# Weight preparation moved to other slots of an expert's steps, and two pairs of experts written out in place of a loop

## The chip, the cores and the metric

The kernel runs on one core of a Trainium2 chip. The metric is the device time of one execution in microseconds; the profile is of one execution. Engines: TensorE (PE, with its weight loads as PEld), VectorE (DVE), ScalarE (ACT), GpSimd (POOL) and SyncE (SP), which only issues DMAs here.

## The reference, cut to what matters

Input `x` is 1 x 256 x 96 x 96, so 9216 tokens of 256 channels. A first layer (channel norm, a frequency filter, 1x1 convolutions, a gate) is not touched by the change. The second is a mixture of experts:

```python
B, L, D = h.shape            # tokens 9216, D 256
E = gate_w.shape[1]          # 8 experts, F 1024
C = max(1, math.ceil(CAPACITY_FACTOR * T / E))      # 1440 places each
logits = x @ gate_w + gate_b
probs = jax.nn.softmax(logits, axis=-1)
idx = jnp.argmax(probs, axis=-1)
prb = jnp.take_along_axis(probs, idx[:, None], axis=1)[:, 0]
one_hot = jax.nn.one_hot(idx, E, dtype=jnp.float32)
pos = (jnp.cumsum(one_hot, axis=0) * one_hot).sum(-1).astype(jnp.int32) - 1
kept = pos < C
buf = jnp.zeros((E, C, D)).at[idx, pos_safe].set(x, mode='drop')
hmid = jax.nn.relu(jnp.einsum('ecd,edf->ecf', buf, w1) + b1[:, None, :])
ybuf = jnp.einsum('ecf,efd->ecd', hmid, w2) + b2[:, None, :]
y_tok = ybuf[idx, jnp.minimum(pos, C - 1)] * (prb * kept)[:, None]
y = jnp.nan_to_num(y_tok.reshape(B, L, D), nan=0.0, posinf=1e4, neginf=-1e4)
```

The result is added to the tokens and written back by channels.

## The kernel before, in words

Up to about 384 us of the span the first layer, the gate and the scatter of token rows into `slot_rows` (8 x 1440 rows in device memory) run. From about 910 us the results are read back, added, transposed and stored. The expert part lies between.

**Steps and slots.** The 11520 places are worked off in 24 steps of 480. Three steps are one expert, six steps (`m` from 0 to 5) are one pair of experts, and there are four pairs. Each step has eight slots (`f` from 0 to 7), one for each 128 of the 1024 hidden units. A place in an expert is written (step in the expert, slot), so (1, 4) is its second step, slot 4; the third and fourth slots are 2 and 3.

**TensorE** issues in every slot `up` (L1375), six matmuls of 480 columns for this slot, and `down` (L1392), six for the slot three before. Six and not two, since x, h and both weight matrices are kept as a high and a low part in 16 bits. In slot 2, after `down` of the former step's slot 7, `turn_rows` transposes the next step's rows (8 transposes, L1359). In slot 3 the first `down` of the step writes banks 3 and 4 again, so it waits until the former sums were taken out: `y0_kept` by ScalarE (`keep_y0`, L680) and `y1_kept` by VectorE (`keep_y1`, L1125). In slots 4 and 6 `turn_y` (L1405) turns the former result, half of it each.

**ScalarE** in each slot: `hidden` (L670 and L671, the high part and the full value of relu), in slot 3 `keep_y0` ahead of it and the rounding of x (L654) behind it, in slots 4 and 6 `scale_y` (L691).

**VectorE** in each slot: `rest_h` (L1116, the low part of h), in slot 3 `keep_y1` ahead of it and `x_rest` behind it, in slots 5 and 7 `guard_y` (L1135 to L1143, five dependent operations for the nan_to_num).

**Weight work for the next expert** is spread over the same slots by hand-written lists, behind `hidden` or `rest_h` of its slot. Each engine works strictly in its written order:

- `PEAK_SLOTS`: eight reductions of |w| over 512 columns, four for w1 and four for w2 (VectorE, L1014).
- `BOUND_SLOTS`: two small products that spread the peaks over partitions (TensorE, L1305); each waits for its four peaks, and on `xe_lo`, as it writes a bank in which turned rows lie.
- `UNIT_SLOTS`: `units_w1`, `units_h`, `units_w2`, chains of one-column operations which make the scales (VectorE, L1026 to L1057).
- `W_SLOTS`: eight roundings to 16 bits, the high parts (ScalarE, L635); the first for each matrix waits for its scale.
- `LO_SLOTS`: the eight low parts (VectorE, L1067). `up` of slot 0 waits for the first four and the first `down` for all eight of the next expert.

SP reloads `w_raw[0]` after the fourth low part and `w_raw[1]` after the eighth; `load_rows` stands between them in its queue. POOL scatters results to `token_y` after each `guard_y`.

**Straight code and loop.** Pair 0 and pair 3 are written out. Pairs 1 and 2 are a loop of two turns on each of the five engines. There a semaphore's threshold is worked out from a register; `hold` adds an increment of `held` behind each such wait:

```python
def hold(eng, semaphore, n, held):
    eng.wait_ge(semaphore, n)
    if not isinstance(n, int):
        eng.sem_inc(held, 1)
```

Of the kernel before, what the change touches and what calls it, by code (L numbers as in the profile page):

```python
# [45 lines left out]
EXPERT_STEPS = CAP // STEP  # L46
# [64 lines left out]
def program(nc, x, wT, b_qv, gate_w, gate_b, w1, w2, b12T, fwd, inv, out):  # L111
    ctx = ExitStack()
    with ctx:
        def sem(name):
            return ctx.enter_context(nc.semaphore(name))
# [77 lines left out]
        PAIR = 2 * EXPERT_STEPS  # L193
# [100 lines left out]
        xe_lo = sem("xe_lo")  # L294
# [22 lines left out]

        W_PARTS = 4
        W_PART = KC * FF // W_PARTS
        PEAK_SLOTS = [(0, 0), (0, 1), (0, 2), (0, 4)] + [(0, 6), (1, 0), (1, 1), (1, 2)]  # L320
        BOUND_SLOTS = [(0, 6), (1, 4)]
        UNIT_SLOTS = [(0, 7), (1, 1), (1, 5)]
        UNITS = 11
        W_SLOTS = [(1, f) for f in (4, 5, 6, 7)] + [(2, f) for f in (0, 1, 2, 3)]
        LO_SLOTS = [(1, 5), (1, 6), (1, 7), (2, 0)] + [(2, 1), (2, 2), (2, 4), (2, 4)]
        Q1, P1, QH, RH, SH, Q2, P2, SY = range(8)
        PAIRS = E // 2
        WARM0, WARM1 = 14, 4
# [12 lines left out]
        @block.sync  # L341
        def _(sp):
            def load_x(k, m, over):
                if past(k, 2):
                    hold(sp, x_turned, k - 1, held)
                sp.dma_start(work_uc[m][:, :, :], x.rearrange("(u p) n -> p u n", p=P)[:, :, bass.ds(k * CHUNK, CHUNK)]
                             ).then_inc(x_loaded[m], 16)

            pipeline(sp, NCH, 2, [(0, load_x)])
            sp.dma_start(basis_f[:, :, :], fwd).then_inc(tables_loaded, 16)  # L350

            def load_basis(k, m, over):
                if past(k, 2):
                    hold(sp, waved, k - 1, held)
                sp.dma_start(basis_i[m], inv[:, bass.ds(k * CHUNK, CHUNK)]).then_inc(basis_loaded[m], 16)

            pipeline(sp, NCH, 2, [(0, load_basis)])

            def load_w1(e):
                if past(e, 1):  # L360
                    hold(sp, w_lo, (e - 1) * (2 * W_PARTS) + W_PARTS, held)
                sp.dma_start(w_raw[0][:, :].rearrange("p (u f) -> p u f", u=KC),
                             w1[bass.ds(e, 1), :, :].rearrange("e (u p) f -> p (e u) f", p=P)).then_inc(w1_loaded, 16)

            def load_w2(e):
                if past(e, 1):
                    hold(sp, w_lo, e * (2 * W_PARTS), held)
                sp.dma_start(w_raw[1][:, :].rearrange("p (u c) -> p u c", u=KF),
                             w2[bass.ds(e, 1), :, :].rearrange("e (u p) c -> p (e u) c", p=P)).then_inc(w2_loaded, 16)


            sp.wait_ge(v_done, CT)
            load_w1(0)
            sp.wait_ge(v_done, 2 * CT)
            load_w2(0)


            sp.wait_ge(placed, PLACED * NCH)
            sp.wait_ge(logits, NCH)
            for m in range(3):  # L380
                sp.wait_ge(scattered[m], 16 * CT * NCH // 3)

            def load_rows(s, m):
                if past(s, 3):
                    hold(sp, prob_done, s - 2, held)
                sp.dma_start(rows[m % 3][:, :, :],
                             slot_rows[bass.ds(s * STEP, STEP), :].rearrange("(j p) c -> p j c", p=SP_)
                             ).then_inc(rows_loaded[m % 3], 16)

            load_rows(0, 0)  # L390
            load_rows(1, 1)

            def pair(i, first, last):
                for m in range(PAIR):
                    if m % EXPERT_STEPS == 0 and not (last and m):
                        load_w1(i * 2 + m // EXPERT_STEPS + 1)
                    if not (last and m + 2 >= PAIR):
                        load_rows(i * PAIR + m + 2, m + 2)
                    if m % EXPERT_STEPS == 0 and not (last and m):
                        load_w2(i * 2 + m // EXPERT_STEPS + 1)  # L400

            pair(0, True, False)
            with sp.Fori(1, PAIRS - 1) as i:
                pair(i, False, False)
            pair(PAIRS - 1, False, True)


            for b in range(2):
                sp.wait_ge(y_out[b], 16 * SJ * STEPS // 2)

            def load_y(k, m, over):
                if past(k, 6):
                    hold(sp, summed, k - 5, held)
                sp.dma_start(y_in[m][:, :, :],
                             token_y[bass.ds(k * CHUNK, CHUNK), :].rearrange("(j p) c -> p j c", p=P)
                             ).then_inc(y_loaded[m], 16)

            pipeline(sp, NCH, 6, [(0, load_y)])
            for b in range(3):
                sp.wait_ge(stored[b], 16 * NCH // 3)  # L420
# [3 lines left out]
        def _(pool):  # L424
# [103 lines left out]
                    scatter_y(STEPS - 1, PAIR - 1)  # L528

            pair(0, True, False)  # L530
            with pool.Fori(1, PAIRS - 1) as i:
                pair(i, False, False)
            pair(PAIRS - 1, False, True)

# [2 lines left out]
        def _(act):  # L537
# [163 lines left out]
            def pair(i, first, last):  # L701
                for m in range(PAIR):
                    s = i * PAIR + m
                    for f in range(KF):
                        if f == 3 and not (first and m == 0):
                            keep_y0(i * PAIR + (m - 1), m - 1, i)
                        hidden(s, m, f, i)
                        if not (last and m >= EXPERT_STEPS) and (m % EXPERT_STEPS, f) in W_SLOTS:
                            round_w(i * 2 + m // EXPERT_STEPS + 1, (m // EXPERT_STEPS + 1) % 2,
                                    W_SLOTS.index((m % EXPERT_STEPS, f)))  # L710
                        if f == 3 and not (last and m == PAIR - 1):
                            x_rounded(i * PAIR + (m + 1), m + 1)
                        if f in (4, 6) and not (first and m == 0):
                            scale_y(i * PAIR + (m - 1), m - 1, (f - 4) // 2,
                                    i * (3 * SJ * 16) + SJ * 16 * ((m - 1) // 2))
                if last:
                    keep_y0(STEPS - 1, PAIR - 1, i)
                    for r in range(2):
                        scale_y(STEPS - 1, PAIR - 1, r, 16 * SJ * ((STEPS - 1) // 2))

            pair(0, True, False)
            with act.Fori(1, PAIRS - 1) as i:
                pair(i, False, False)
            pair(PAIRS - 1, False, True)

# [15 lines left out]
        def _(dve):  # L741
# [435 lines left out]
                        guard_y(STEPS - 1, PAIR - 1, r)  # L1177

            pair(0, True, False)
            with dve.Fori(1, PAIRS - 1) as i:  # L1180
                pair(i, False, False)
            pair(PAIRS - 1, False, True)

# [11 lines left out]
        def _(pe):  # L1195
# [225 lines left out]
            def pair(i, first, last):  # L1421
                for m in range(PAIR):
                    for f in range(KF):
                        up(i * PAIR + m, m, f, i)
                        if not (first and m == 0 and f < 3):
                            dm, df = divmod(m * KF + f - 3, KF)
                            down(i * PAIR + dm, dm, df, i)
                        if not (last and m >= EXPERT_STEPS) and (m % EXPERT_STEPS, f) in BOUND_SLOTS:
                            pe.wait_ge(xe_lo, i * PAIR + m + 2)
                            bound(i * 2 + m // EXPERT_STEPS + 1, BOUND_SLOTS.index((m % EXPERT_STEPS, f)))  # L1430
                        if f in (4, 6) and not (first and m == 0):
                            turn_y(i * PAIR + (m - 1), m - 1, (f - 4) // 2)
                        if f == 2 and not (last and m == PAIR - 1):
                            e = i * 2 + m // EXPERT_STEPS + 1
                            turn_rows(i * PAIR + (m + 1), m + 1, i * 32 + ((m + 1) // 3 + 1) * 16,
                                      (None, e * UNITS + 1, e * UNITS + 8)[0 if last and m >= EXPERT_STEPS
                                                                        else m % EXPERT_STEPS])
                if last:
                    for f in (KF - 3, KF - 2, KF - 1):
                        down(STEPS - 1, PAIR - 1, f, i)  # L1440
                    for r in range(2):
                        turn_y(STEPS - 1, PAIR - 1, r)

            pair(0, True, False)
            with pe.Fori(1, PAIRS - 1) as i:
                pair(i, False, False)
            pair(PAIRS - 1, False, True)

# [74 lines left out]
```

## Time and profile before

| | us |
|---|---|
| median of 3 runs | 969.73 |
| lowest and highest | 967.04, 969.97 |
| the profiled execution | 970.27 |
| its span | 968.5 |
| TensorE busy (matmul) | 845.3 (87%) |
| VectorE busy | 696.0 (72%) |
| ScalarE busy | 608.4 (63%) |
| GpSimd busy | 272.4 (28%) |
| load of `w_raw`, 1 MB, median from issue to landing | 5.8 |

The granted TensorE clock is 1.00 of full speed in the stretch 384 to 885 us, and 0.934 over the whole span. In the timelines a row is a start, a length, the engine, the line with its operation and tiles, how many were merged, and in brackets the idle time ahead of it and what ended it. Matmuls overlap in these rows, so the distance between two starts is what counts. Steps are counted from 0 and the `up` of slot 3 is the first `up` behind a row of L1359.

### The profile page before, as it was taken

Reading aid. Unit: us, or ns where it says so; the run is one execution under the profiler, and the core shown is the slowest. Engines: PE = TensorE matmul, PEld = TensorE weight load, DVE = VectorE, ACT = ScalarE, POOL = GpSimd, SP = SyncE. Lnnn points to the kernel's source line nnn. Section 1 sums busy time; section 2 is a strip of 40 time slices with the busy share of each in tenths; the row PEclk is TensorE's granted clock in tenths of the full one; section 3 lists DMA queues with packets and bytes.
Section 4 is the critical chain, followed back from the end, with each engine's and each line's share of the span. In section 5 each row is a group of like instructions: output and inputs, shape, how many; then the busy total and the mean of one; then the engine's idle time right before and its main releaser. Section 6 shows DMA issues by size and latency. Waiting matters only on the chain.

```text
span 968.5 us, 16322 instructions
## 1 busy us (share of the span) xinstructions
PE 845.3 (87%) x4958; PEld 558.4 (58%) x4958; DVE 696.0 (72%) x1577; ACT 608.4 (63%) x926; POOL 272.4 (28%) x294
## 2 busy tenths in 40 slices
PE   5555769999999968999999999999999999999364
PEld 4454638988888965555555545545555555554153
DVE  6997858988788862577776776766867777655553
ACT  5887846734444452686776766866867768766233
POOL 3344046621565651011121221111121222111300
PEclk9895969999999967999999999999999999999776
DMA  6459966401231116023051051230330511000199
GB/s 188 131 168 232 228 160 220 155 1 56 82 111 66 64 48 181 23 88 96 1 160 24 11 161 42 86 101 7 110 81 21 159 47 48 6 1 21 54 383 345
DMA packets 58539, 100.91 MB, mean 104 GB/s; under 512 B 6422, under 2 KB 37194, under 8 KB 58344
## 3 DMA queue, kind: packets, MB, share of 16 engines
q1 hardware_dynamic: 38936, 50.91, 17.9%
q0 software_dynamic: 13664, 38.93, 14.1%
q10 hardware_dynamic: 5872, 10.29, 2.8%
q8 instruction: 28, 0.46, 0.2%
q14 instruction: 39, 0.32, 0.1%
HBM read 51.76 MB, written 53.47 MB: 109 GB/s over the span
## 4 chain that ended last, share of the span: by engine, by line
PE 60%; DVE 11%; issue 7%; DMA 6%; ACT 6%; POOL 2%; DVEq 0%; ACTq 0%; POOLq 0%; SPq 0%
PE banks L1392 20%; PE banks L1375 20%; PE banks L1336 4%; PE banks L1275 3%; DMA out_dram<-planar 3%; PE banks L1405 2%; PE banks L1328 2%; PE banks L1202 2%; PE banks L1210 2%; DVE hi L883 2%; DMA slot_rows<-ut,slot 2%; DVE y L1125 2%; POOL slot_rows L506 1%; DVE peaks L1014 1%; ACT h L671 1%
## 5 line engine op out<-in xcount | busy, mean ns | idle before, releaser
L1392 PE MATMUL banks<-h_hl,w_hl 128*128 128x480 f16 x1152 | 264.2, 366 | 11.1 <-DVE y L1125 11.1
L1375 PE MATMUL banks<-x_hl,w_hl 128*128 128x480 f16 x1152 | 264.9, 367 | 0.0
L670 ACT ACTIVATE h_hl<-banks,b_here,units 128x480 f16<-128x480 f32 x192 | 144.1, 751 | 136.8 <-PE banks L1375 131.5
L517 POOL DMA_INDIRECT token_y<-y_rows,number x96 | 104.7, 1091 | 440.7 <-DVE y_rows L1143 421.6
L1116 DVE TENSOR_TENSOR h_hl<-h,h_hl 128x480 f16<-128x480 f32 x192 | 125.7, 655 | 136.6 <-ACT h L671 133.4
L1392 PEld LDWEIGHTS banks<-h_hl,w_hl 128*128 128x128 f16 x1152 | 111.2, 98 | 136.6 <-issue 19.4
L1375 PEld LDWEIGHTS banks<-x_hl,w_hl 128*128 128x128 f16 x1152 | 112.8, 98 | 106.9 <-issue 0.5
L671 ACT ACTIVATE h<-banks,b_here,units 128x480 f32<-128x480 f32 x192 | 142.6, 743 | 0.0
L506 POOL DMA_INDIRECT slot_rows<-ut,slot x72 | 79.1, 1098 | 83.3 <-DVE slot L1006 66.8
L1336 PE MATMUL banks<-wv,fc 128*128 128x256 f32 x288 | 75.9, 394 | 0.0
L1202 PE MATMUL banks<-ident,work 128*128 128x128 f32 x288 | 45.6, 311 | 20.6 <-DMA work<-in_x 7.8
L491 POOL TENSOR_TENSOR work<-work,ut 128x1024 f32<-128x1024 f32 x18 | 43.1, 2392 | 70.1 <-ACT ut L605 46.2
L1275 PE MATMUL banks<-wq_hl,hi 128*128 128x256 f32 x288 | 58.5, 295 | 1.6 <-DVE lo L885 1.6
L567 ACT ACTIVATE ut<-xt,shift,rstd 128x256 f32<-128x256 f32 x72 | 37.4, 590 | 35.6 <-DMA slot_rows<-ut,slot 30.2
L744 DVE BATCH_NORM_STATS2 bn<-xt 128x6 f32<-128x256 f32 (+1 forms) x144 | 54.6, 414 | 0.2
L1336 PEld LDWEIGHTS banks<-wv,fc 128*128 128x128 f32 x288 | 50.6, 195 | 5.1
L1210 PE MATMUL banks<-ident,total 128*128 128x128 f32 x144 | 28.0, 363 | 28.7 <-DVE total L1188 23.5
L1202 PEld LDWEIGHTS banks<-ident,work 128*128 128x128 f32 x288 | 37.9, 161 | 23.5 <-issue 20.6
L1210 PE MATMUL banks<-ident,work 128*128 128x128 f32 x144 | 23.7, 317 | 29.6 <-ACT work L567 25.0
L1275 PEld LDWEIGHTS banks<-wq_hl,hi 128*128 128x128 f32 x288 | 46.0, 193 | 5.5 <-issue 2.0
L1067 DVE SCALAR_TENSOR_TENSOR w_hl<-w_raw,units,w_hl 128x512 f16<-128x512 f32 x64 | 46.8, 747 | 0.2
L691 ACT ACTIVATE y_rows<-banks,prob 120x256 f32<-120x256 f32 x96 | 40.2, 471 | 10.5 <-PE banks L1405 8.0
(157 smaller groups left out, 1379.9 us busy)
## 6 DMA issues: line engine op xcount, KB each, us to landing
w_raw<-in_w SPq DMA_DIRECT2D x16, 1024.0 KB, 5.8
slot_rows<-ut POOLq DMA_DIRECT2D x8, 1590.0 KB, 26.5
rows<-slot_rows SPq DMA_DIRECT2D x24, 496.9 KB, 7.3
work<-in_x SPq DMA_DIRECT2D x18, 512.0 KB, 3.7
token_y<-ut POOLq DMA_DIRECT2D x6, 1536.0 KB, 7.1
y_in<-token_y SPq DMA_DIRECT2D x18, 512.0 KB, 11.5
out_dram<-planar ACTq DMA_DIRECT2D x18, 512.0 KB, 6.2
ut<-in_inv SPq DMA_DIRECT2D x18, 96.0 KB, 2.3
```

The source lines that it names most:

```text
L506: pool.indirect_dma_start(out=slot_rows[:, :], out_offset=bass.IndirectOffsetOnAxis(slot[m % 3][:, j:j + 1], 0), in_=ut[:, m % 3 * CT + j, ...
L517: pool.indirect_dma_start(out=token_y[:, :], out_offset=bass.IndirectOffsetOnAxis(number[m % PAIR][:, j:j + 1], 0), in_=y_rows[m % 2][:, j ...
L670: act.activation(h_hl[f % 4][:, 0, :], part, ACT.Relu, bias=bias, scale=unit)
L671: act.activation(h32[f % 2][:, :], part, ACT.Relu, bias=bias, scale=unit).then_inc(h_ready, 1)
L744: dve.bn_stats(bn6[:, j, :], xt[:, bass.ds(k * CT + j, 1), :].rearrange("p j c -> p (j c)")).then_inc(done, 1)
L1116: dve.tensor_tensor(part[:, 1, :], h32[f % 2][:, :], part[:, 0, :], ALU.subtract).then_inc(h_lo, 1)
L1202: last = pe.transpose(tokens_of(bank)[:, j, u * P:(u + 1) * P], src[:, u, j * P:(j + 1) * P], ident[:, :])
L1210: last = pe.transpose(banks[:, bank + u, j * P:(j + 1) * P], src(j)[:, u * P:(u + 1) * P], ident[:, :])
L1275: pe.matmul(out_tile, a[:, u, :], w[:, b, u, :], start=n == 0, stop=False)
L1336: pe.matmul(o, fc[:, u, bass.ds(k * CHUNK + j * P, P)], wv[:, u, :], start=u == 0, stop=False)
L1375: last = pe.matmul(o, w1_hl[b][:, wp, u, f * P:(f + 1) * P], x_hl[m % 2][:, xp, u, :], start=n == 0, stop=n == 5)
L1392: last = pe.matmul(banks[:, 3 + u, 0:STEP], w2_hl[b][:, wp, f, u * P:(u + 1) * P], part[:, hp, :], start=f == 0 and wp + hp == 0, stop=f = ...
```

## The change

Four of the lists get other places, with the bound products and scales to match; a slot may now hold two roundings, so ScalarE's lookup goes over all eight. The wait of the bound product asks for the x part of the step itself where it stands in slot 0. The loops over pairs 1 and 2 become plain Python loops, so that the instructions are written out, on SP, GpSimd, ScalarE, VectorE and TensorE.

```diff
-        PEAK_SLOTS = [(0, 0), (0, 1), (0, 2), (0, 4)] + [(0, 6), (1, 0), (1, 1), (1, 2)]
-        BOUND_SLOTS = [(0, 6), (1, 4)]
-        UNIT_SLOTS = [(0, 7), (1, 1), (1, 5)]
+        PEAK_SLOTS = [(0, 0), (0, 1), (0, 4), (0, 6)] + [(1, 0), (1, 1), (1, 4), (1, 4)]
+        BOUND_SLOTS = [(1, 0), (1, 6)]
+        UNIT_SLOTS = [(1, 0), (1, 1), (2, 0)]
         UNITS = 11
-        W_SLOTS = [(1, f) for f in (4, 5, 6, 7)] + [(2, f) for f in (0, 1, 2, 3)]
-        LO_SLOTS = [(1, 5), (1, 6), (1, 7), (2, 0)] + [(2, 1), (2, 2), (2, 4), (2, 4)]
+        W_SLOTS = [(1, 4), (1, 5), (1, 5), (1, 7)] + [(2, 1), (2, 1), (2, 5), (2, 5)]
+        LO_SLOTS = [(1, 6), (1, 6), (2, 0), (2, 1)] + [(2, 4), (2, 4), (2, 6), (2, 6)]
...
-            with sp.Fori(1, PAIRS - 1) as i:
+            for i in range(1, PAIRS - 1):
                 pair(i, False, False)
...
-                        if not (last and m >= EXPERT_STEPS) and (m % EXPERT_STEPS, f) in W_SLOTS:
-                            round_w(i * 2 + m // EXPERT_STEPS + 1, (m // EXPERT_STEPS + 1) % 2,
-                                    W_SLOTS.index((m % EXPERT_STEPS, f)))
+                        if not (last and m >= EXPERT_STEPS):
+                            for n in range(2 * W_PARTS):
+                                if W_SLOTS[n] == (m % EXPERT_STEPS, f):
+                                    round_w(i * 2 + m // EXPERT_STEPS + 1, (m // EXPERT_STEPS + 1) % 2, n)
...
-                            pe.wait_ge(xe_lo, i * PAIR + m + 2)
+                            pe.wait_ge(xe_lo, i * PAIR + m + (2 if f > 2 else 1))
```

The replacement of the loop stands five times, once for each engine.

## Rows read from the trace of the kernel before

**Rows 1.** The page's chain that ended last, share of the span by line.
```profile
PE banks L1392 20%; PE banks L1375 20%; PE banks L1336 4%; PE banks L1275 3%; DMA out_dram<-planar 3%; PE banks L1405 2%; PE banks L1328 2%; PE banks L1202 2%; PE banks L1210 2%; DVE hi L883 2%; DMA slot_rows<-ut,slot 2%; DVE y L1125 2%; POOL slot_rows L506 1%; DVE peaks L1014 1%; ACT h L671 1%
```

**Rows 2.** TensorE's waits, 384 to 910 us: us in total, times, longest.
```profile
PE banks L1392 <- DVE y L1125: 11.1, 21, 1.5
```

**Rows 3.** Timeline of steps without weight work (start, length, engine, line).
```profile
843.46 1.38 PE L1375 MATMUL banks<-x_hl,w_hl 128*128 128x480 f16 x6
...
861.35 1.38 PE L1375 MATMUL banks<-x_hl,w_hl 128*128 128x480 f16 x6
...
862.76 0.75 ACT L670 ACTIVATE h_hl<-banks,b_here,units 128x480 f16<-128x480 f32 x1 [1.04 <-PE banks L1375]
...
864.19 0.66 DVE L1116 TENSOR_TENSOR h_hl<-h,h_hl 128x480 f16<-128x480 f32 x1 [1.77 <-ACT h L671]
864.60 1.38 PE L1375 MATMUL banks<-x_hl,w_hl 128*128 128x480 f16 x6
864.76 0.77 DVE L1125 TENSOR_SCALAR y<-banks,units,b12s 128x480 f32<-128x480 f32 x1
865.82 1.38 PE L1392 MATMUL banks<-h_hl,w_hl 128*128 128x480 f16 x6
...
884.91 1.38 PE L1375 MATMUL banks<-x_hl,w_hl 128*128 128x480 f16 x6
```

**Rows 4.** Timeline of step 1, straight code, slots 3 and 4.
```profile
404.29 0.66 DVE L1116 TENSOR_TENSOR h_hl<-h,h_hl 128x480 f16<-128x480 f32 x1 [0.58 <-ACT h L671]
404.69 1.38 PE L1375 MATMUL banks<-x_hl,w_hl 128*128 128x480 f16 x6
404.86 0.68 DVE L1014 TENSOR_REDUCE peaks<-w_raw 128x1 f32<-128x512 f32 x1
405.46 0.77 DVE L1125 TENSOR_SCALAR y<-banks,units,b12s 128x480 f32<-128x480 f32 x1
...
406.38 1.38 PE L1392 MATMUL banks<-h_hl,w_hl 128*128 128x480 f16 x6 [0.30 <-DVE y L1125]
...
410.02 0.28 PE L1305 MATMUL banks<-peaks,ones 128*128 128x4 f32 x2
...
410.16 0.63 PE L1405 MATMUL banks<-ident,y 128*120 128x128 f32 x4
```

**Rows 5.** Timeline of step 2, VectorE at slot 3.
```profile
426.63 0.75 DVE L1067 SCALAR_TENSOR_TENSOR w_hl<-w_raw,units,w_hl 128x512 f16<-128x512 f32 x1
427.29 0.77 DVE L1125 TENSOR_SCALAR y<-banks,units,b12s 128x480 f32<-128x480 f32 x1
```

**Rows 6.** Timeline: a rounding and what follows, a scale, a guard and what follows.
```profile
410.29 0.72 ACT L635 ACTIVATE w_hl<-w_raw,units 128x512 f16<-128x512 f32 x1
...
410.90 0.83 ACT L691 ACTIVATE y_rows<-banks,prob 120x256 f32<-120x256 f32 x2
...
414.04 0.15 DVE L1051 TENSOR_REDUCE units<-banks 128x1 f32<-128x4 f32 x1
...
420.28 0.42 DVE L1135 TENSOR_SCALAR y_bad<-y_rows 120x512 int32<-120x512 f32 x1
...
422.88 0.64 DVE L1116 TENSOR_TENSOR h_hl<-h,h_hl 128x480 f16<-128x480 f32 x1
```

**Rows 7.** Timeline of step 6, the first in the loop.
```profile
513.32 1.38 PE L1375 MATMUL banks<-x_hl,w_hl 128*128 128x480 f16 x6
...
515.25 1.38 PE L1392 MATMUL banks<-h_hl,w_hl 128*128 128x480 f16 x6 [0.54 <-DVE y L1125]
```

**Rows 8.** Timeline around the loop's back edge.
```profile
643.78 0.66 DVE L1116 TENSOR_TENSOR h_hl<-h,h_hl 128x480 f16<-128x480 f32 x1 [2.52 <-issue]
...
648.18 1.38 PE L1392 MATMUL banks<-h_hl,w_hl 128*128 128x480 f16 x6 [1.49 <-DVE y L1125]
```

**Rows 9.** Instruction queues, 384 to 512 us: packets, MB, share of 16 engines.
```profile
q8 instruction: 5, 0.08, 0.3%
q14 instruction: 4, 0.03, 0.1%
```

More of the change, by code:

```diff
@@ L530, in _ @@
             pair(0, True, False)
-            with pool.Fori(1, PAIRS - 1) as i:
+            for i in range(1, PAIRS - 1):
                 pair(i, False, False)
@@ L721, in _ @@
             pair(0, True, False)
-            with act.Fori(1, PAIRS - 1) as i:
+            for i in range(1, PAIRS - 1):
                 pair(i, False, False)
@@ L1179, in _ @@
             pair(0, True, False)
-            with dve.Fori(1, PAIRS - 1) as i:
+            for i in range(1, PAIRS - 1):
                 pair(i, False, False)
@@ L1444, in _ @@
             pair(0, True, False)
-            with pe.Fori(1, PAIRS - 1) as i:
+            for i in range(1, PAIRS - 1):
                 pair(i, False, False)
```

## Prediction

> **What bounds the kernel now.** I read the chain of waits by line first: TensorE's up matmuls (L1375) and down matmuls (L1392) hold 20% of the span each, more than all else [rows 1]. The waits of TensorE in the expert part come next: it waits for one thing there, VectorE's `y` at L1125 (`keep_y1`), 21 times, 11.1 us in all [rows 2]. So the expert part runs at TensorE's rate, save one short stop in each step of 480 slots. Everything before and after this part keeps its code.
>
> How long a step is with no stop, two steps near the end show, in which no weight work is left: from one `up` of slot 3 at 843.46 to the next at 864.60 is 21.14 us, and the `down` behind it starts 1.22 us after its `up`, with no idle time [rows 3]. A bound product adds 0.14 us (410.02 to the transpose at 410.16) [rows 4]. The last step lacks the turning of rows, so the `up` at 884.91 comes only 20.31 us after 864.60: turning costs 0.83 us [rows 3].
>
> From the `up` at 404.69 (step 1) [rows 4] to that at 884.91 (step 23) there are 22 steps in 480.22 us. Without stops they would take 22 x 21.14 + 13 bound products x 0.14 - 0.83 = 466.07 us. The stops are 14.15 us. The wait view gives 11.1 because it counts only idle time behind the modelled end of the matmuls: the row at 406.38 says 0.30 idle, but the start is 1.69 us after the `up`, 0.47 more than 1.22 [rows 4].
>
> **Where one stop comes from.** In the clean step [rows 3], `up` of slot 2 starts at 861.35, ScalarE's `hidden` at +1.41, VectorE's `rest_h` at +2.84 (864.19), `keep_y1` at 864.76, 0.77 long, over at 865.53. In a stopped step the `down` follows the end of `keep_y1` by 0.15 us (405.46 + 0.77 = 406.23, `down` at 406.38 [rows 4]). So the clean step was ready at 865.68 for a start at 865.82: a margin of 0.14 us. A peak reduction put between `rest_h` and `keep_y1` delays the latter by 0.60 (404.86 to 405.46 [rows 4]); 0.60 - 0.14 = 0.46, the 0.47 found. A low-part operation there delays it by 0.66 (426.63 to 427.29 [rows 5]), which gives 0.52. Both fit.
>
> **Part 1, weight work out of slots 2 and 3.** Slot 2 holds such an operation on VectorE in all of the 20 steps 1 to 20: peak reductions in the first and second step of an expert, a low part in the third. The change moves them to slots 4 and 6. ScalarE's roundings leave slots 2 and 3 of the third step too. In straight code this takes away the whole stop: 0.47, 0.47 and 0.53 in turn. Over 20 steps that is about 7 x 0.53 + 13 x 0.47 = 9.8 us. I check what becomes late next, with the start of `up` of a slot as zero; a slot is 2.43 us, two `ups` and `downs` of 1.215.
>
> Second step of an expert, VectorE. `rest_h` of slot 4 at +2.84 and two peaks (1.2) end before slot 5's `rest_h`. `guard_y` in slot 5 takes 2.60 from its start to the next operation (420.28 to 422.88 [rows 6]); then slot 6 `rest_h` and two low parts (0.57 + 1.32), slot 7 `rest_h` and again 2.60. Counting forward from slot 3, the second `guard_y` ends 16.8 us after slot 3's `up`; slot 0 of the third step then has `rest_h`, and `units_w2`, four dependent operations of some 0.15 [rows 6], which has its reciprocal at about 17.9. ScalarE wants that scale for the first of two roundings in slot 1, whose `up` starts at 15.6; its two `hidden` operations end at 15.6 + 1.41 + 0.75 + 0.74 = 18.5, with overlap 18.3. It is there 0.4 us early.
>
> Third step, ScalarE. Two roundings in slot 1 cost 0.61 each from start to start (410.29 to 410.90 [rows 6]), so slot 2's `hidden` begins about 0.1 us late. That leaves about 0.04 of the margin of 0.14. By the full row of 0.72 each it would be 0.3 late and the stop 0.2. I take the overlapped value, because consecutive rows overlap so everywhere, and keep 7 x 0.2 = 1.4 us as the upper bound; below nothing it can't go, since TensorE has no time left to gain there.
>
> The bound products move to slot 0 and slot 6 of the second step, two slots behind the last peak each, as before; they need the older x only. `units_w1` in slot 0 ends its first operation near 18.0 after slot 3's `up` of the step before, and turning rows, which waits for it, begins at 20.3. The second matrix's low parts end in slot 6 in place of slot 4, 9 us ahead of the first `down` that reads them. SP's reload of `w_raw` follows them: the first by a slot, the second by two, with 18 us or more to its first reader against 5.8 us to landing (the table ahead). `load_rows` queues behind the second reload on SP; its rows are wanted almost two steps later. POOL's scatters follow `guard_y` and nobody waits for them here. I cost all this at nothing; if that cover fails, rows or weights come late by a part of 5.8 us in seven places.
>
> **Part 2, the middle pairs written out.** It removes register arithmetic and `held` increments before waits, 12 steps of it, on all engines, and one back edge. In the loop the stop is longer: `up` at 513.32 to `down` at 515.25 is 1.93, a stop of 0.71 against 0.47 in straight code [rows 7]. That is 0.24 x 12 = 2.9 us. At the back edge VectorE stood 2.52 us with nothing to wait for, and the `down` at 648.18 shows 1.49 idle where its neighbours show 0.54 to 0.62 [rows 8]: 0.95 us. TensorE itself ran through. In sum 9.8 + 2.9 + 0.95 = 13.7 from below, against the 14.15 counted from the spans; I take 14.1, as the spans miss no idle time, and the last step's stop (after 884.91, about 0.83 - 0.14 = 0.69) remains, since it has no weight work to lose.
>
> The profiled execution took 970.27 us about its span of 968.5; 970.27 - 14.1 = 956.2. The median of the runs is 969.73, 0.5 lower: 955.6. With 0.4 for small leftovers in the third steps, 956.0.
>
> One rule of the Trainium skill bears on part 2. The row first: instruction queues moved 5 + 4 packets in the straight first pair (384 to 512) [rows 9], where no step stopped longer than its weight work explains, while the back edge cost VectorE 2.52 us [rows 8]. "Runtime: NRT & Kernel Launch", section "Instruction fetch mechanics", says that straight code is streamed ahead in blocks, each crossing "mostly hidden", and that a taken branch outside the window fetches before it goes on. Taken alone, the branch half would have stopped TensorE too, some 2.5 us instead of 0.95, and the sum would be 15.7; the trace of TensorE shows 0.95. Its word "mostly" is the last rival below.
>
> **Rivals.**
> A. The work moved becomes the bound in the third step of each expert. Two roundings stand ahead of slot 2's `hidden`; if `units_w2` is 0.6 us later than worked out, the margin of 0.14 is gone and a stop of about 0.6 stands in 7 steps. For it: `guard_y` runs through VectorE's queue ahead of `units_w2`, and in the trace of before a `rest_h` of that place started only as `guard_y` let go of the engine, at 422.88 [rows 6]. Against it: then three low parts and `units_w2` preceded it, now two low parts. 955.6 + 7 x 0.6 = 959.8.
> B. Taking the work out does nothing for the stop (it moves to another short wait, say `rest_h` late behind what is packed into slots 4 and 6) and only the loop's share is gained: 969.73 - 3.8 = 965.9. Against it: the clean step of rows 3 runs without stop, with the same `guard_y` in slots 5 and 7.
> C. Slower: the written-out code is fetched late. Place: VectorE's and ScalarE's streams in pairs 1 and 2. Price: a packet not hidden costs TensorE what the back edge did, 0.95 us; at nine packets a pair, 18 x 0.95 = 17.1, so 955.6 + 17.1 = 972.7. It decides from about 15 exposed crossings, where it eats the 14.1. For it: the middle pairs' straight code doubles what is streamed without a loop. Against it: pair 0 and pair 3 are straight and showed none.
>
> **How the numbers follow.** Forecast (953.5 to 958.5) 0.78, A 0.13, B 0.05, C 0.04. The range 953 to 961 holds the forecast and A: down by the spread of the runs (967.04 to 969.97), up by the 1.4 and 4.2 us of the third step. A change under 0.3% (2.9 us) is about what can't be told from none. B lies 3.8 below the median and counts mostly as faster. Faster 0.94, same 0.03, slower 0.03.
>
> **What would show it.** Right: TensorE's waits for L1125 fall from 21 to about one, near the end; every step of pairs 0 to 3 takes 21.14 or 21.28; no gap of 2.5 us on VectorE or ScalarE between pairs; the loop's extra 0.24 gone. A shows as waits for L1125 in each third step only, with ScalarE's first rounding of slot 1 released by `units`. B shows as 20 waits of 0.3. C shows as idle time named "issue" on VectorE or ScalarE inside pairs 1 and 2. I am wrong if the time is over 961 or the steps still differ between pairs.

## The result and the profile after

The changed kernel takes 956.6 us (median of 4 runs, 953.64 to 957.44) against 969.57 us (967.04 to 969.97): a ratio of 0.9866, 95% interval 0.9839 to 0.9893. The profiled execution took 956.91 us with a span of 955.1. The forecast was 956.0.

The page after: engines' busy time, then the chain by engine and the head of the chain by line.

```profile
PE 845.8 (89%) x4958; PEld 562.9 (59%) x4958; DVE 696.1 (73%) x1577; ACT 607.1 (64%) x926; POOL 275.6 (29%) x294
...
PE 71%; DMA 6%; DVE 6%; issue 4%; ACT 3%; POOL 2%; ACTq 0%; DVEq 0%; POOLq 0%; SPq 0%
PE banks L1376 24%; PE banks L1393 24%; PE banks L1337 5%; PE banks L1276 3%; DMA out_dram<-planar 3%; PE banks L1406 2%; PE banks L1360 2%; PE banks L1329 2%; PE banks L1203 2%; PE banks L1211 2%; DVE hi L884 2%; DMA slot_rows<-ut,slot 2%; POOL slot_rows L506 1%; PE banks L1268 1%; ACT ut L567 1%
```

The work on tiles is the same to the instruction (the counts behind each x), TensorE's busy time within 0.5 us; the span is 13.4 us shorter. `up` and `down` (lines are one further on) go from 20% to 24% of the chain each, and VectorE's `y` has left it [rows 1]. TensorE's waits, 384 to 890 us, have the line of [rows 2] left once:

```profile
PE banks L1393 <- DVE y L1126: 0.5, 1, 0.5
```

Timeline after, third step of the first expert (step 2), from the end of `guard_y` in the step before to the `down` that used to stop (start, length, engine, line):

```profile
422.02 0.64 DVE L1117 TENSOR_TENSOR h_hl<-h,h_hl 128x480 f16<-128x480 f32 x1
...
422.58 0.15 DVE L1052 TENSOR_REDUCE units<-banks 128x1 f32<-128x4 f32 x1
...
422.95 0.16 DVE L1057 RECIPROCAL units<-units 128x1 f32<-128x1 f32 x1
...
423.29 1.38 PE L1376 MATMUL banks<-x_hl,w_hl 128*128 128x480 f16 x6
423.56 1.32 ACT L635 ACTIVATE w_hl<-w_raw,units 128x512 f16<-128x512 f32 x2
...
424.79 0.74 ACT L670 ACTIVATE h_hl<-banks,b_here,units 128x480 f16<-128x480 f32 x1
...
426.20 0.66 DVE L1117 TENSOR_TENSOR h_hl<-h,h_hl 128x480 f16<-128x480 f32 x1 [1.14 <-ACT h L671]
426.54 1.38 PE L1376 MATMUL banks<-x_hl,w_hl 128*128 128x480 f16 x6
426.78 0.77 DVE L1126 TENSOR_SCALAR y<-banks,units,b12s 128x480 f32<-128x480 f32 x1
427.76 1.38 PE L1393 MATMUL banks<-h_hl,w_hl 128*128 128x480 f16 x6
```

Where rows 5 had a low part between `rest_h` and `keep_y1`, `keep_y1` now follows at 426.78 and `down` starts 1.22 us after its `up`, with no bracket. And the windows (length, then busy time and count of each engine, granted clock, DMA share, GB/s): TensorE has no idle time at all in 487 us.

```profile
384.00:871.00 487.00, 487.00 (x2595) 259.05 (x2594) 355.56 (x708) 362.19 (x582) 98.74 (x88) 1.00 0.23 65
```

**The measure used from here on.** Runs of one kernel differ by 1 to 5 us. In the traces a like difference lies ahead of the expert part: the `up` of slot 3 of step 1 starts between 401.5 and 405.4 us on the chips first used, with equal code. The stretch from that `up` to the one of step 22 has none of this. It was 459.91 us before (864.60 - 404.69) and is 445.88 after (851.11 - 405.23): 14.03 us gone. The span shows 13.4, as the stretch began 0.54 us later (405.23 for 404.69) and the end, from the last step's `up` on, was 0.1 us longer; neither holds changed code. Called "the stretch" below, with 445.88 as its base.

### The profile page after: what moved, and what is told of

Its sections match the earlier page's. It is cut to its first block, busy times and chain, and to the rows that moved or that the text cites. A ratio compares the mean times of both kernels' runs of the same rounds, so it can differ in the third digit from the quotient of the medians.

```text
span 955.1 us, 15111 instructions
## 1 busy us (share of the span) xinstructions
PE 845.8 (89%) x4958; PEld 562.9 (59%) x4958; DVE 696.1 (73%) x1577; ACT 607.1 (64%) x926; POOL 275.6 (29%) x294
## 3 DMA queue, kind: packets, MB, share of 16 engines
q1 hardware_dynamic: 38936, 50.91, 17.9%
## 4 chain that ended last, share of the span: by engine, by line
PE 71%; DMA 6%; DVE 6%; issue 4%; ACT 3%; POOL 2%; ACTq 0%; DVEq 0%; POOLq 0%; SPq 0%
PE banks L1376 24%; PE banks L1393 24%; PE banks L1337 5%; PE banks L1276 3%; DMA out_dram<-planar 3%; PE banks L1406 2%; PE banks L1360 2%; PE banks L1329 2%; PE banks L1203 2%; PE banks L1211 2%; DVE hi L884 2%; DMA slot_rows<-ut,slot 2%; POOL slot_rows L506 1%; PE banks L1268 1%; ACT ut L567 1%
## 5 line engine op out<-in xcount | busy, mean ns | idle before, releaser
L517 POOL DMA_INDIRECT token_y<-y_rows,number x96 | 107.1, 1116 | 424.2 <-DVE y_rows L1144 402.4
L1211 PE MATMUL banks<-ident,total 128*128 128x128 f32 x144 | 30.3, 383 | 27.1 <-DVE total L1189 22.3
```

The lines of the kernel that those rows point to most:

```text
L517: pool.indirect_dma_start(out=token_y[:, :], out_offset=bass.IndirectOffsetOnAxis(number[m % PAIR][:, j:j + 1], 0), in_=y_rows[m % 2][:, j ...
L1211: last = pe.transpose(banks[:, bank + u, j * P:(j + 1) * P], src(j)[:, u * P:(u + 1) * P], ident[:, :])
```

## The experiments

The theory: TensorE stops in a step for as long as VectorE's `keep_y1` (or ScalarE's `keep_y0`) is later than a point 0.14 us after its natural one, and all that counts is what stands ahead of it in its engine's queue in slot 2; the loop makes each stop longer, and its back edge adds one.

### The two halves apart

`slots_only`: the changed kernel with the loops back (the same on all five engines).

```diff
-            for i in range(1, PAIRS - 1):
+            with dve.Fori(1, PAIRS - 1) as i:
```

> The new slot lists, with the loop over pairs 1 and 2 kept on all engines. My theory (a stop is the delay of VectorE's keep_y1 behind the weight operation of slot 2, less a margin of 0.14 us, and the loop adds 0.24 us to each stop): in straight code no stop but the last; in the loop 0.24 - 0.14, some 0.1 to 0.2 us in each of 12 steps, and about 0.95 more behind the back edge. That is 2.4 us more than the changed kernel, 959 us. Rival (register work in the loop makes most of the loop's stops, the slots little): 12 stops of about 0.7 stay, 965 us.

Measured: 962.74 us (961.94 to 966.79), ratio 0.9930 (0.9914 to 0.9947); stretch 454.78. In straight steps no stop. In the loop, by distance of starts, 0.14 or 0.15 us in first and second steps and 0.27 or 0.28 in third ones; the last is a little over what was expected. The back edge was the miss: one step of 28.06 us where the changed kernel has 21.27, so 6.8 us and not 0.95. That is pursued below.

`unroll_only`: the kernel before with the five loops written out.

> The old slot lists, with pairs 1 and 2 written out on all engines. Theory: stops of 0.47, 0.47 and 0.53 us in all 20 steps 1 to 20, the back edge's 0.95 gone: 9.8 us of stops left, 965.8 us. Rival (straight code is fetched late): idle time named issue on VectorE or ScalarE within the pairs, and 970 us or more.

Measured: 966.05 us (964.62 to 966.34), ratio 0.9965 (0.9953 to 0.9978); stretch 455.75. All 20 steps stop by 0.46 to 0.53 us, third ones the longest. Its waits of TensorE:

```profile
PE banks L1392 <- DVE y L1125: 7.0, 21, 0.5
```

Still 21 waits as in [rows 2], but the longest is 0.5 and not 1.5. No late fetch: VectorE and ScalarE run as in pair 0. So writing out took 4.16 us off the stretch, and the slots 9.87 (455.75 - 445.88) on top.

### Which engine's loop costs what

`old_act_loop` and `old_dve_loop`: as `unroll_only`, with one engine's loop kept.

> The old slot lists; only ScalarE keeps the loop, the other four engines are written out. Theory: the 0.24 us a step is ScalarE's, whose hidden starts 1.67 us after its up in the loop against 1.41 in straight code. Expected: stops of about 0.71 in pairs 1 and 2, little more than that at the back edge, since ScalarE alone catches up; 3.0 us over the kernel with the loops all written out, 968.8. Rival (VectorE's waits cost it): stops of 0.47 throughout, 965.8.

> The old slot lists; only VectorE keeps the loop. Theory: stops of 0.47 to 0.53 as in straight code in all steps, but the 2.5 us that VectorE stands at the back edge still reach TensorE, as hidden of slot 2 waits for rest_h of slot 0: one stop of about 1.5. In sum 1.0 us over the kernel with the loops all written out, 966.8. Rival: stops of 0.71 in pairs 1 and 2, 969.

Measured: ScalarE's loop 968.29 us, ratio 0.9994 (0.9983 to 1.0006), stretch 459.12, 3.37 over `unroll_only`, with stops of 0.74 to 0.81 in the 12 middle steps and nothing special at the edge. VectorE's loop 967.14 us, ratio 0.9972 (0.9962 to 0.9981), stretch 456.52, 0.77 over it, with stops as in straight code and one of 1.20 at the edge. The longer stops of the loop are ScalarE's; the back edge reaches TensorE through VectorE. Together these two are 4.14 of the 4.16 us, which leaves nothing for the loops of the other three engines. Whether it is the thresholds from registers or the increments of `held` that cost ScalarE its time was not taken apart. The edge came out at 0.73 where 1.0 was expected.

### The size of a stop

`peak_in_02` and `two_peaks_12`: the changed kernel with one peak back in slot 2 of first steps, and with two in slot 2 of second steps.

```diff
-        PEAK_SLOTS = [(0, 0), (0, 1), (0, 4), (0, 6)] + [(1, 0), (1, 1), (1, 4), (1, 4)]
+        PEAK_SLOTS = [(0, 0), (0, 1), (0, 2), (0, 6)] + [(1, 0), (1, 1), (1, 4), (1, 4)]
```

```diff
-        PEAK_SLOTS = [(0, 0), (0, 1), (0, 4), (0, 6)] + [(1, 0), (1, 1), (1, 4), (1, 4)]
+        PEAK_SLOTS = [(0, 0), (0, 1), (0, 4), (0, 6)] + [(1, 0), (1, 1), (1, 2), (1, 2)]
```

> The changed kernel with the third peak reduction of the first matrix back in slot 2 of the first step. Theory: stops of 0.46 us in steps 3, 6, ... 18 alone, six of them, 2.8 us, 959.4 us; all other steps without a stop.

> The changed kernel with the last two peak reductions of the second matrix in slot 2 of the second step in place of slot 4. Theory: keep_y1 is 2 x 0.60 late, less the margin of 0.14: a stop of 1.06 us in the 7 second steps 1, 4, ... 19 and none in others, 7.4 us, 964. Rival (the stop is not proportional to the work in slot 2, but a fixed cost of any work there): 0.46 a step, 959.8.

Measured, one run each: 957.9 us and 961.91 us, 1.5 and 2 us under what was expected. The stretches take the start of the run out and hit it: 448.66 (+2.78, six stops of 0.45 to 0.47) and 453.25 (+7.37, seven stops of 1.05 or 1.06), no stop in any other step. Timeline of `two_peaks_12`, step 1:

```profile
401.66 1.38 PE L1376 MATMUL banks<-x_hl,w_hl 128*128 128x480 f16 x6
401.83 1.27 DVE L1015 TENSOR_REDUCE peaks<-w_raw 128x1 f32<-128x512 f32 x2
403.02 0.77 DVE L1126 TENSOR_SCALAR y<-banks,units,b12s 128x480 f32<-128x480 f32 x1
...
403.93 1.38 PE L1393 MATMUL banks<-h_hl,w_hl 128*128 128x480 f16 x6 [0.89 <-DVE y L1126]
```

The two peaks hold `keep_y1` back by 1.19, and `down` is 2.27 after its `up`, 1.05 over 1.22. The stop is the work ahead less the margin, not a fixed cost.

### ScalarE's side

`round_in_22`: two roundings from slot 1 to slot 2 of third steps, ahead of `keep_y0`.

```diff
-        W_SLOTS = [(1, 4), (1, 5), (1, 5), (1, 7)] + [(2, 1), (2, 1), (2, 5), (2, 5)]
+        W_SLOTS = [(1, 4), (1, 5), (1, 5), (1, 7)] + [(2, 2), (2, 2), (2, 5), (2, 5)]
```

> The changed kernel with the two roundings of slot 1 of the third step put into slot 2, ahead of ScalarE's keep_y0. Theory: keep_y0 ends 2 x 0.61 later, 0.36 us past the point at which TensorE is ready, so the wait is for ScalarE's y (L680) in 7 third steps, 0.36 us each by distance of starts: 2.5 us, 959.1. Rival (only VectorE's keep_y1 counts): no stop, 956.6.

Measured: 959.54 us (one run), stretch 449.09 (+3.21), seven stops of 0.45 or 0.46 where 0.36 was expected, and the wait has another name. Timeline of its step 2:

```profile
424.93 1.33 ACT L635 ACTIVATE w_hl<-w_raw,units 128x512 f16<-128x512 f32 x2
...
425.48 1.38 PE L1376 MATMUL banks<-x_hl,w_hl 128*128 128x480 f16 x6
425.65 0.77 DVE L1126 TENSOR_SCALAR y<-banks,units,b12s 128x480 f32<-128x480 f32 x1
426.16 0.74 ACT L680 ACTIVATE y<-banks,b12s,units 128x480 f32<-128x480 f32 x1
...
427.16 1.38 PE L1393 MATMUL banks<-h_hl,w_hl 128*128 128x480 f16 x6 [0.30 <-ACT y L680]
```

`keep_y1` is long over; `down` starts 0.26 us after ScalarE's `y` ends (426.90). I had taken 0.15, VectorE's value of rows 4, and the difference of 0.11 makes up the 0.10 missing.

`late_scale` prices rival A: `units_w2` one slot later, in slot 1 of third steps.

```diff
-        UNIT_SLOTS = [(1, 0), (1, 1), (2, 0)]
+        UNIT_SLOTS = [(1, 0), (1, 1), (2, 1)]
```

> The changed kernel with units_w2 one slot later, in slot 1 of an expert's third step, where ScalarE's two roundings wait for its scale. It prices rival A. Theory: the scale comes about 19.6 us after slot 3's up of the second step, the roundings begin 1.3 us later than now, hidden of slot 2 starts 1.45 us late, and less the margin of 0.14 TensorE stops 1.3 us in each third step, 7 times: 9 us more than the changed kernel, 965.7. Rival (ScalarE has room there and catches up): no stop, 956.6.

Measured: 965.35 us (962.66 to 966.68), ratio 0.9954 (0.9934 to 0.9975); stretch 454.95 (+9.07), seven stops of 1.29 or 1.30. Timeline of its step 2:

```profile
422.78 0.16 DVE L1057 RECIPROCAL units<-units 128x1 f32<-128x1 f32 x1
...
423.04 1.34 ACT L635 ACTIVATE w_hl<-w_raw,units 128x512 f16<-128x512 f32 x2 [1.24 <-DVE units L1058]
...
424.28 0.73 ACT L670 ACTIVATE h_hl<-banks,b_here,units 128x480 f16<-128x480 f32 x1
```

Counted from slot 3's `up` of the step before (403.36 here, 405.23 in the changed kernel), the reciprocal is over 1.70 us later than in the changed kernel (19.58 against 17.88). The rounding starts 1.35 later (19.68 against 18.33), since it had some 0.4 to spare, and `hidden` of slot 2 starts 1.36 later. From there the lateness reaches TensorE, less what was left of the margin: 1.30. Rival A's mechanism is real; the changed kernel stays clear of it, with the reciprocal over at 423.11 and the rounding at 423.56.

### Order instead of place

`y1_before_weights`: the old slot lists, written out, with `keep_y1` ahead of the weight work of slot 2.

```diff
-                        if f == 3 and some:
-                            keep_y1(before, m - 1, i)
                         rest_h(s, m, f)
+                        if f == 2 and some:
+                            keep_y1(before, m - 1, i)
```

> The old slot lists, pairs written out, and VectorE's keep_y1 moved from the head of slot 3 to a place in slot 2 behind rest_h and ahead of the weight operation. All weight work stays in slots 2 and 3. Theory: order is all that matters, so the stops vanish as in the changed kernel, 956.6 us. Rival (the work in slots 2 and 3 overloads VectorE or ScalarE whatever the order): stops stay, 962 or more.

Measured: 958.11 us (957.62 to 958.84), ratio 0.9889 (0.9868 to 0.9910); stretch 447.22 (+1.34). No stop at any `down` of slot 3, with all weight work where it had been. So neither engine was overloaded; the order was the fault. The 1.34 us are mostly 0.17 us in each second step, at another place:

```profile
409.85 0.30 PEld L1305 LDWEIGHTS banks<-peaks,ones 128*128 128x128 f32 x2 [0.36 <-DVE x_hl L1102]
```

The bound product in slot 4 waits for `x_rest`, which slot 3's stop had covered in the kernel before. The changed kernel has this product in slot 6.

`y1_before_rest`: the changed kernel with `keep_y1` ahead of slot 2's `rest_h`.

```diff
-                        if f == 3 and some:
+                        if f == 2 and some:
                             keep_y1(before, m - 1, i)
                         rest_h(s, m, f)
```

> The changed kernel with keep_y1 ahead of rest_h of slot 2. Theory: it then starts when the down of the former step ends, about 0.6 us earlier; the stop of the last step (0.69 us, where no rows are turned) goes, nothing else changes: 0.7 us off TensorE's path, 955.9 us, too little for the clock of the whole run but plain in the trace. Rival: rest_h of slot 2 is late by 0.7 us and its down of slot 5 waits: a new stop.

Measured: 955.21 us (953.58 to 956.62), ratio 0.9866 (0.9842 to 0.9889). The last step's wait for L1126 is gone:

```profile
868.46 1.38 PE L1376 MATMUL banks<-x_hl,w_hl 128*128 128x480 f16 x6
868.66 0.78 DVE L1126 TENSOR_SCALAR y<-banks,units,b12s 128x480 f32<-128x480 f32 x1 [1.56 <-PE banks L1393]
...
869.74 1.38 PE L1393 MATMUL banks<-h_hl,w_hl 128*128 128x480 f16 x6
```

`down` starts 1.28 us after its `up` there, against 1.90 in the changed kernel (871.43 to 873.33). The stretch, which ends before that step, is 445.88, with no new stop. By the trace this is the best kernel of all, by 0.6 us; the runs can't tell it from the changed kernel.

### The back edge

`slots_only` had a back edge of 6.8 us. Its timeline there:

```profile
632.80 0.40 SPq L368 DMA_DIRECT2D w_raw<-in_w  x1
...
635.35 0.73 DVE L1144 COPY_PREDICATED y_rows<-y_bad,y_fix 120x512 f32<-120x512 int32 x1
...
641.93 0.66 DVE L1117 TENSOR_TENSOR h_hl<-h,h_hl 128x480 f16<-128x480 f32 x1 [5.84 <-issue]
...
645.75 2.56 PE L1393 MATMUL banks<-h_hl,w_hl 128*128 128x480 f16 x6 [4.26 <-DVE y L1126]
```

VectorE stands 5.84 us where it stood 2.52 [rows 8], right after SP has issued the 1 MB reload of the second matrix, which the new low-part slots have moved towards the edge. TensorE waits 4.26 us, and then runs slowly: six matmuls in 2.35 us (645.75 to 648.10) where 1.22 is usual. The windows say why: the granted clock is 0.50 of 2.4 GHz, so 1.2, for 646 to 650 us, after the idle stretch (0.81 for 640 to 646). The 6.8 us are thus two costs: a stop of 4.4 us, and 2.4 us for matmuls at the lower clock (the next six take 2.40, 648.10 to 650.50).

```profile
640.00:646.00 6.00, 1.74 (x10) 0.73 (x9) 3.67 (x6) 3.19 (x5) 0.00 (x0) 0.81 0.14 48
646.00:650.00 4.00, 4.00 (x11) 1.47 (x10) 2.12 (x5) 1.11 (x3) 0.00 (x0) 0.50 0.10 8
650.00:656.00 6.00, 6.00 (x31) 3.10 (x30) 1.94 (x4) 3.63 (x6) 0.00 (x0) 0.95 0.34 80
```

Two kernels tell whether the reload is the cause. `loop_reload_after` is `slots_only` with the reload held back past the edge; `before_reload_at_edge` is the kernel before with it pushed onto the edge.

```diff
                     if m % EXPERT_STEPS == 0 and not (last and m):
+                        if not (first and m == 0):
+                            hold(sp, h_lo, (i * PAIR + m) * KF + 3, held)
                         load_w2(i * 2 + m // EXPERT_STEPS + 1)
```

(in the second kernel `+ 0` in place of `+ 3`.)

> The new slot lists with the loop on all engines, and the reload of w_raw[1] held back until rest_h of slot 2 of an expert's first step, that is past the loop's back edge (in slots_only it was issued 3.3 us ahead of VectorE's last operation before the edge, and VectorE then stood 5.84 us). Theory M (the fetch of the loop's first instructions shares the DMA engines with the 1 MB reload and waits for it): VectorE stands about 2.5 us at the edge, as before, TensorE's stop there is near 1 us, in sum about 959 us. Rival N (the gap comes of the shorter lead that VectorE and ScalarE have there, or of chance): 5 to 6 us again, 962 to 963.

> The kernel before, with the reload of w_raw[1] held back by some 7 us, until rest_h of slot 7 of an expert's third step, so that at the loop's back edge it runs while VectorE and ScalarE fetch. Theory M: VectorE or ScalarE stands 5 us or more at the edge where it was 2.5 and 3.4, and TensorE's stop of 1.66 there becomes 3 to 6 us: 971 to 974 us. Rival N: no change, 969.5.

They ran on another chip, on which the kernel before took 976.69 us, so only ratios and the stretch compare (a straight step takes 21.13 to 21.31 us there too). `loop_reload_after`: 965.42 us, ratio 0.9889 (0.9872 to 0.9905) against 0.9930 of `slots_only`; stretch 448.55 against 454.78. VectorE's gap is 2.33 us, put down to ScalarE's `h`, and TensorE's stop at the edge 0.88, at a granted clock of 1.00:

```profile
643.38 0.66 DVE L1119 TENSOR_TENSOR h_hl<-h,h_hl 128x480 f16<-128x480 f32 x1 [2.33 <-ACT h L673]
...
647.20 1.38 PE L1395 MATMUL banks<-h_hl,w_hl 128*128 128x480 f16 x6 [0.72 <-DVE y L1128]
```

`before_reload_at_edge`: 983.22 us, ratio 1.0065 (1.0048 to 1.0082); stretch 465.60, 5.69 over the kernel before, 5.54 of it in the step of the edge (28.50 for 22.96):

```profile
646.92 0.40 SPq L368 DMA_DIRECT2D w_raw<-in_w  x1
...
654.76 0.66 DVE L1118 TENSOR_TENSOR h_hl<-h,h_hl 128x480 f16<-128x480 f32 x1 [5.39 <-issue]
...
659.17 2.56 PE L1394 MATMUL banks<-h_hl,w_hl 128*128 128x480 f16 x6 [4.40 <-DVE y L1127]
```

By the runs this kernel lost 6.5 us to the kernel before, where 1.5 to 4.5 was expected. The stop itself, 4.56, lies in the 3 to 6 forecast; some 2.6 us more are matmuls at the granted clock of 0.50 (658 to 662 us), which the expectation had left out.

Taken from one and given to the other, the reload makes and unmakes the long gap. The instruction queue shows where in the gap the time goes. The DMA view of `before_reload_at_edge`, from the end of VectorE's last operation (649.37) on, first for 649.4 to 652.6 and then for 652.6 to 653.0 us (packets, MB, share of 16 engines):

```profile
q1 hardware_dynamic: 1009, 1.02, 96.5%
...
q1 hardware_dynamic: 74, 0.08, 69.7%
q14 instruction: 1, 0.01, 5.1%
```

While the reload and the rows behind it fill the 16 DMA engines there is no instruction packet; then one of 8 KB comes, and 2.1 us after it VectorE goes on. All five kernels in which VectorE loops have such a packet 1.9 to 2.1 us ahead of VectorE's restart:

| kernel | VectorE's last operation over | packet starts | VectorE restarts |
|---|---|---|---|
| `old_dve_loop` | 636.28 | 636.67 | 638.60 |
| `loop_reload_after` | 641.04 | 641.44 | 643.38 |
| before | 641.25 | 641.79 | 643.78 |
| `before_reload_at_edge` | 649.37 | 652.63 | 654.76 |
| `slots_only` | 636.08 | 639.83 | 641.93 |

With no reload in flight the packet starts 0.4 or 0.5 us after VectorE's last operation, with one 3.3 or 3.8 us after it. So the packet comes some 3 us later, and that is nearly all by which the gap is longer. That it is VectorE's, and that its request stood in a queue behind the reload's, is read from these times; the trace names neither its engine nor the time of the request (in `slots_only` another packet starts at 637.71). In this light the two parts of the change belong together: with the loop kept, the new slots lose some 6 us of their gain at the one back edge in the profiled run (the three other runs of `slots_only`, 961.94 to 963.49 us, must have lost less).

## Why the prediction was right, point by point

**The floor.** The stretch with no stop was forecast from two clean steps [rows 3], with bound products and turning added. From step 1 to step 23 that gave 466.07 us; measured are 466.20 (871.43 - 405.23). Every step takes 21.14 or 21.28 to 21.31 us.

**Part 1** was put at 9.8 us; `unroll_only` against the changed kernel gives 9.87. The margin of 0.14 and the delays of 0.60 and 0.66 gave 0.46 and 0.52; written-out code shows 0.46 to 0.53 in all 20 steps.

**What becomes late next.** VectorE's way through the second step was counted forward: second `guard_y` over at 16.8 after slot 3's `up`, scale at 17.9, rounding at 18.3, `hidden` 0.1 us late. The rows after, with 405.23 as zero: 16.8 (422.02), 17.9 (423.11), 18.3 (423.56), and `hidden` at 424.79, 1.50 after its `up` in place of 1.41. The allowance of 0.4 us for leftovers in third steps was not needed: there are none.

**Part 2** was mis-sized. The step read 2.9 + 0.95 = 3.85; the stretch of `unroll_only` says 4.16. ScalarE's share alone is 3.37 us over 12 steps, 0.28 a step and not 0.24, which I had from one step of the loop, a first one; its second steps stopped by 0.77, 0.31 over straight code. VectorE's edge alone is 0.77, where 0.95 was put for it. The two errors partly cancel, and the sum from below, 13.7, came out 0.3 short.

**From stretch to time.** I subtracted 14.1 from the profiled execution; the stretch lost 14.03, but 0.6 us came back in code that is not changed (see the measure above), within what equal code varies by. The median fell by 13.0. That 956.0 met 956.6 so closely is in part luck: the number was taken from the spans (14.15), which hides the 0.3 missing in part 2, and the 0.4 added for leftovers that did not come stood in for the 0.6 lost elsewhere.

**The covers.** All moved work put at nothing was at nothing in straight code. One of them, SP's reload, I judged only by its reader, 18 us away. It had a second customer that I didn't look for, the back edge. As the change removes the edge, this cost nothing; in the profiled run of `slots_only` it cost some 5.8 us more than I had put for the edge.

**Rival B** did not come: the wait view has one wait for `keep_y1` left, not 20 short ones.

**Rival C**, a late fetch in straight code, fell: 9 to 10 instruction packets in 128 us of written-out middle pairs, about the number of [rows 9], and TensorE busy throughout. What the Trainium skill says of straight code, "mostly hidden" ("Runtime: NRT & Kernel Launch", section "Instruction fetch mechanics"), holds in this trace. Its rule on taken branches fits the gap of VectorE, 2.3 to 5.8 us in five kernels. TensorE did not stop at its own back edge in any trace here, so the price of some 2.5 us that the prediction drew from that rule for TensorE was rightly left out of its sum.

## What to carry to other kernels

When one engine paces a stage and still stops briefly in each round, look at what stands ahead of the releasing instruction in its engine's queue in the very slot before; the stop is that work less a margin that a clean round shows, and moving or reordering it costs nothing while the engine has room elsewhere. Then follow the moved work forward by start-to-start times to the next instruction that waits for it, since a scale that came 1.70 us later than in the changed kernel cost 1.30 us in each step concerned. If a loop stays, keep large DMAs off its back edge.

## What the runs showed that I had not expected

- The gap of VectorE at a loop's back edge was 2.3, 2.3 and 2.5 us in the three kernels whose 1 MB reload was well ahead of it or behind it, and 5.4 and 5.8 us in the two that issued it just ahead.
- After an idle stretch of TensorE of 4.3 us (4.4 in `before_reload_at_edge`) the granted clock was 0.50 in the stretch from 646 to 650 us (658 to 662). Six matmuls then take 2.35 us in place of 1.22, in all 2.4 of the 6.8 us. After idle stretches of 0.7 us (`loop_reload_after`) and 1.5 us (before) it stayed at 1.00.
- The loop's waits cost nothing that TensorE felt on VectorE (stops as in straight code, but for the edge), but 0.28 us a step on ScalarE. With the new slots 0.14 of it showed in first and second steps, as the margin of 0.14 took the rest.
- TensorE started 0.26 us after the end of ScalarE's `y` (`round_in_22`), and 0.15 us after VectorE's [rows 4].
